# First feed-forward layer: GpSimd normalises one block, and the order of the front's root, copies, logits and softmax steps is changed

**Profiler page.** The page is one execution under the profiler, slowest core; times in us unless marked ns, Lnnn a source line. Parts: engine busy times, 40 slices in busy tenths (PEclk is TensorE's granted clock), DMA queues, the critical chain, the costliest instruction groups (busy, mean ns, idle before and its releaser), DMA issues.

```text
span 1150.7 us, 23627 instructions
## 1 busy us (share of the span) xinstructions
PE 1031.4 (90%) x7535; PEld 561.0 (49%) x7537; DVE 772.6 (67%) x1565; ACT 871.0 (76%) x1250; POOL 460.1 (40%) x675
## 2 busy tenths in 40 slices
PE   8998999978888787998899898989899988999996
PEld 4466999945555121222122222222224568999854
DVE  6898787758996524434254657467768678778866
ACT  4326777735887999999999999999997236777610
POOL 1003666457730423422221323431413335677755
PEclk8999999999998899999999999999999999999998
DMA  8911555445766221020201122120100944566654
GB/s 287 276 55 53 171 167 168 151 124 168 225 201 190 68 69 52 11 65 10 65 10 37 35 69 78 34 70 19 48 1 28 317 144 148 164 189 184 173 173 151
DMA packets 125717, 133.79 MB, mean 116 GB/s; under 512 B 13224, under 2 KB 111888, under 8 KB 125616
## 3 DMA queue, kind: packets, MB, share of 16 engines
q1 hardware_dynamic: 109056, 90.95, 24.9%
q0 software_dynamic: 14448, 39.47, 12.3%
q10 hardware_dynamic: 2112, 2.10, 0.5%
HBM read 80.43 MB, written 52.04 MB: 115 GB/s over the span
## 4 chain that ended last, share of the span: by engine, by line
PE 26%; ACT 24%; issue 15%; DVE 10%; POOL 3%; DVEq 1%; DMA 1%; ACTq 0%; POOLq 0%
ACT wide L2026 23%; PE banks L2398 6%; PE banks L1910 6%; PE banks L2323 4%; PE banks L2410 3%; POOL f_region L1349 2%; PE banks L1884 2%; PE banks L2332 2%; DVE x_res L1603 1%; PE banks L2386 1%; DVE wide L1630 1%; DVEq L2606 1%; PE banks L1924 1%; DVE attn_lines_parts L202 1%; DVE f_xnt L2617 1%
## 5 line engine op out<-in xcount | busy, mean ns | idle before, releaser
L2026 ACT ACTIVATE wide<-banks 128x1536 f32<-128x1536 f32 (+1 forms) x384 | 492.5, 1490 | 4.4 <-PE banks L1884 3.1
L1910 PE MATMUL banks<-wide,attn_attend_v_now 128*32 128x512 f32 (+3 forms) x2560 | 288.2, 541 | 2.4 <-POOL wide L2036 2.2
L2036 POOL TENSOR_SCALAR_AFFINE_SELECT wide<-wide 128x256 f32<-128x256 f32 (+1 forms) x320 | 115.8, 391 | 390.3 <-ACT wide L2026 387.8
L1884 PE MATMUL banks<-attn_attend_q_now,attn_attend_k_now 32*128 32x512 f16 (+3 forms) x1280 | 150.7, 354 | 57.0 <-ACT wide L2026 55.1
L1884 PEld LDWEIGHTS banks<-attn_attend_q_now,attn_attend_k_now 32*128 32x128 f16 x1280 | 38.7, 91 | 292.3 <-ACT wide L2026 247.8
L659 POOL DMA_INDIRECT f_region<-xn_rows,f_token_of x79 | 78.5, 994 | 125.1 <-DVE f_token_of L890 82.6
L2081 DVE COPY sums<-banks 128x512 f32<-128x512 f32 x32 | 22.1, 691 | 135.2 <-PE banks L1910 135.0
L2398 PE MATMUL banks<-f_xnt 128*128 128x128 f32 x752 | 101.5, 278 | 10.1 <-DVE f_more L2624 6.3
L2086 DVE RECIPROCAL below<-below 128x512 f32<-128x512 f32 x32 | 107.3, 3353 | 1.1
L2398 PEld LDWEIGHTS banks<-f_xnt 128*128 128x128 f32 x752 | 91.3, 191 | 15.3 <-ACT f_xnt L2476 9.6
L2506 POOL DMA_INDIRECT last_rows_in<-xn_rows,f_spare x72 | 70.3, 976 | 66.9 <-DVE f_stage L2567 23.7
(11 more groups left out here) (366 smaller groups left out, 1784.4 us busy)
## 6 DMA issues: line engine op xcount, KB each, us to landing
y_half<-f_xnt SPq DMA_DIRECT2D x94, 128.0 KB
y_slots<-wide SPq DMA_DIRECT2D x79, 128.0 KB, 1.7
attn_v<-f_more SPq DMA_DIRECT2D x32, 256.0 KB
attn_attend_v_now<-attn_v SPq DMA_DIRECT2D x32, 256.0 KB, 3.4
x_res<-L_attn_x SPq DMA_DIRECT2D x8, 512.0 KB, 7.7
xn_rows<-f_w_all SPq DMA_DIRECT2D x8, 512.0 KB, 5.1
attn_q<-attn_lines_q_out SPq DMA_DIRECT2D x8, 512.0 KB, 3.5
attn_k<-attn_lines_k_out SPq DMA_DIRECT2D x8, 512.0 KB, 4.1
```

The source lines that it names most:

```text
L1884: last = pe.matmul(score[i % SLOTS][:, j, column:column + columns(u)], k_now[rows, kt * P:(kt + 1) * P], q_now[rows, qc * QW + c0:(qc + 1) ...
L1910: last = pe.matmul(out_bank[qc][rows, c0:QW], v_now[:, kt, rows], probs[:, place, column:column + columns(u)], start=(kt == 0), stop=(u == ...
L2026: act.activation(probs_flat[:, at:at + width_of[i]], score_flat[i % SLOTS][:, 0:width_of[i]], ACT.Exp, scale=SCALE).then_inc(sem.exp_done, 1)
L2036: pool.affine_select(out=part, in_=part, compare_op=ALU.is_ge, fill=0.0, base=0, pattern=[[0, part.shape[1]], [1, P]], channel_multiplier= ...
```

**Starting point.**

- median of 3 runs: 1151.9 us (1151.79 to 1153.61)
- the profiled execution's own time: 1152.4 us
- its span in the profile: 1150.7 us
- granted TensorE clock, mean over the span: 0.982 of full
- busy share: PE, ACT, DVE, POOL: 90%, 76%, 67%, 40%

**Reference program.**

```python
x = L0_attn_x
x = x + 0.5 * ffn(layernorm(x), ...)       # first feed-forward: the change is here
x = x + attention(layernorm(x), ...)
x = x + 0.5 * ffn(layernorm(x), ...)

def layernorm(x):  return (x - mean(x)) / sqrt(var(x) + 1e-5)

def ffn(xf):                               # 4096 tokens, 16 experts in 4 groups
    p = softmax(xf @ gate_w.T)
    s = p + gate_b                         # group score = sum of its best two; keep best 2 groups, then best 2 experts
    y = sum over the 2 experts of p[e] * ((silu(xf@We1[e]+be1[e]) * (xf@We3[e]+be3[e])) @ We2[e] + be2[e])
    z = (silu(xf@ws1+bs1) * (xf@ws3+bs3)) @ ws2 + bs2        # shared expert
    return y + z
```

**Change tried.** GpSimd normalises block 3 (before: ScalarE), after VectorE's first reciprocal. ScalarE takes the second half's root ahead of its copy of block 1, and copies the turned blocks 0 to 4, 6 and 7; VectorE copies block 5 only. TensorE computes the first logits behind block 4 (before: behind block 5) and turns them behind block 5. Its filling products on constants are 48 at the start (before: 42) and 10 behind block 1 (before: 4 behind block 1 and 4 behind block 2). ScalarE's dummy exponential, which brings the table load, stands ahead of the copy of the first logits. The softmax's maximum and subtraction are a function of their own, `shift`, which is called for each half just ahead of the rest of that half's softmax; the order of VectorE's instructions there stays the same.

```diff
-        ACT_BLOCKS, DVE_TURNED = (1, 2, 3), (BLOCKS - 2, BLOCKS - 1)
+        ACT_BLOCKS, POOL_BLOCK, DVE_BLOCKS = (1, 2), 3, (0, 4, 5, 6, 7)
+        ACT_TURNED, DVE_TURNED = (0, 1, 2, 3, 4, 6, 7), 5
 
         def wait_staged(eng, n):
 
             if n in ACT_BLOCKS:
                 eng.wait_ge(sem.act_staged, ACT_BLOCKS.index(n) + 1)
+            elif n == POOL_BLOCK:
+                eng.wait_ge(sem.pool_staged, 1)
             else:
-                eng.wait_ge(sem.staged, sum(m not in ACT_BLOCKS for m in range(n)) + 1)
+                eng.wait_ge(sem.staged, DVE_BLOCKS.index(n) + 1)
+
+        def wait_turned_kept(eng, n):
+
+            if n == DVE_TURNED:
+                eng.wait_ge(sem.dve_xnt_ready, DC)
+            else:
+                eng.wait_ge(sem.xnt_ready, DC * (ACT_TURNED.index(n) + 1))
...
             def logits_of(half):
-                pe.wait_ge(sem.xnt_ready, DC * (HALF, BLOCKS - len(DVE_TURNED))[half])
+                wait_turned_kept(pe, (HALF, BLOCKS)[half] - 1)
                 if half:
-                    pe.wait_ge(sem.dve_xnt_ready, DC * len(DVE_TURNED))
+                    wait_turned_kept(pe, DVE_TURNED)
...
             pe.wait_ge(sem.filled, 1)
-            keep_busy(42)
+            keep_busy(48)
             pe.wait_ge(sem.filled, 2)
             for n in range(BLOCKS):
                 wait_staged(pe, n)
                 if n >= 2:
-                    pe.wait_ge(sem.xnt_ready, DC * (n - 1))
+                    wait_turned_kept(pe, n - 2)
...
                 if n == 0:
                     gate_weights()
-                if n in (1, 2):
-                    keep_busy(4)
-                if n == HALF + 1:
+                if n == 1:
+                    keep_busy(10)
+                if n == HALF:
                     pe.wait_ge(sem.gate_ready, 1)
                     logits_of(0)
-                if n == HALF + 2:
+                if n == HALF + 1:
                     turn_logits(0)
             logits_of(1)
...
             keep_tiles(0)
             normalize(2)
-            keep_tiles(1)
             take_root(1)
-            normalize(3)
-            keep_tiles(2)
-            keep_tiles(3)
-            keep_tiles(4)
-            keep_tiles(5)
+            for n in (1, 2, 3, 4):
+                keep_tiles(n)
+            act.activation(hint[:], s.root[:, 0:1], ACT.Exp)
             keep_logits(0)
-            act.activation(hint[:], s.root[:, 0:1], ACT.Exp)
+            keep_tiles(6)
             take_exp(0)
+            keep_tiles(7)
             keep_logits(1)
             take_exp(1)
...
         def _(pool):
             fill_constants(pool, core, sem.filled)
+            pool.wait_ge(sem.rstd_ready, 1)
+            for t in range(POOL_BLOCK * BT, (POOL_BLOCK + 1) * BT):
+                last = pool.tensor_scalar(stage[:, POOL_BLOCK, t % BT, :], x[:, t, :], s.mean[:, t:t + 1], s.rstd[:, t:t + 1],
+                                          ALU.subtract, ALU.mult)
+            last.then_inc(sem.pool_staged, 1)
             pool.wait_ge(sem.gate_loaded, 16 * 7)
...
             for i in range(HALF, BLOCKS):
                 normalize(i)
-            for i in DVE_TURNED:
-                keep_tiles(i)
+            keep_tiles(DVE_TURNED)
             dve.wait_ge(sem.filled, 2)
...
+            shift(0)
             softmax(0)
+            shift(1)
             softmax(1)
             multiply(0)
```

More of the change, by code:

```diff
@@ L325, in ffn @@
         sem = semaphores(nc, tag, "filled half_ready gate_loaded shared_loaded experts_loaded "
-                         "stat_step var_ready root_ready rstd_ready shift_ready gate_turned gate_ready staged act_staged stage_stored turned "
+                         "stat_step var_ready root_ready rstd_ready shift_ready gate_turned gate_ready staged act_staged pool_staged stage_stored turned "
                          "be_ready widened xnt_ready dve_xnt_ready logits_ready logits_kept logits_turned "
@@ L761, in _, with shift @@
             pairs = region[:, 9 * TILES * E:9 * TILES * E + TILES * G * 6].rearrange("p (q m) -> p q m", m=6)
-            def softmax(half):
+            def shift(half):
                 some = slice(half * HALF * BT, (half + 1) * HALF * BT)
-                wide = slice(half * HALF * BT * E, (half + 1) * HALF * BT * E)
-                groups = slice(half * HALF * BT * G, (half + 1) * HALF * BT * G)
                 of_block = lambda ap: ap[:, some].rearrange("p (b j) -> p b j", j=BT)
@@ L772, in softmax @@
                                   ).then_inc(sem.shifted, 1)
+            def softmax(half):
+                some = slice(half * HALF * BT, (half + 1) * HALF * BT)
+                wide = slice(half * HALF * BT * E, (half + 1) * HALF * BT * E)
+                groups = slice(half * HALF * BT * G, (half + 1) * HALF * BT * G)
                 dve.wait_ge(sem.exp_ready, half + 1)
```

**Estimate beforehand.** The prediction took the second half's chain from root through normalising, turning, copies and second logits to the shared products as the bound. Taking 1.0 us off 1151.9 us, with nothing changing after 100 us, gave 1150.9 us, range 1149.4 to 1152.4.

**After the run.** About level: a run takes 0.18% less time than it did.

| | before | changed |
|---|---|---|
| median of 20 runs | 1152.26 us (1150.54 to 1156.02) | 1150.01 us (1148.03 to 1153.77) |
| ratio, 95% interval | | 0.9982 (0.9974 to 0.9991) |
| the profiled execution's own time | 1152.4 us | 1152.16 us |
| its span | 1150.7 us | 1150.5 us |

The change makes the kernel faster by 0.18%, or 2.1 us (1.0 to 3.0 us by the interval). The two profiled executions differ by 0.2 us only, so the traces have to be read by stages.

The account below looks back on a forecast made before the run.

Parts of the forecast that it names:

- A sooner start of the shared products reaches the gathers undiminished: After the shared products start at 36.09 us, TensorE runs unwaiting until 98.18; a sooner start reaches gathers and end nearly undiminished.
- The root's place gives 1.0 us: In the front, the root at 21.64 us no longer follows block 1's 1.10 us copy; VectorE's normalising ends about 1.0 us sooner.
- The last two copies: Ahead of the second logits, copies of blocks 6 and 7, 2.60 us on VectorE, become 1.1 us each on ScalarE.
- GpSimd takes 2.09 us from ScalarE: Block 3's 2.09 us of normalising leave ScalarE; GpSimd needs about 1.7 us from 13.5 on, at 0.41 us per pass.
- The filling: On TensorE in the front, ten filling products behind block 1 can hold block 2 back by some tenths of a us.
- Softmax and routing: VectorE's first softmax starts three to four us sooner; routing keeps ahead by about 2 us until it waits for shared products.
- Interlock, the way to a slower end: TensorE, ScalarE and VectorE interlock in the front; second logits 2.5 us later, end 1154.4 us; chance of over 0.2% slower 0.07.

**Why the prediction was right in its time and wrong in its reasons.**

The main cause of the gain: the shared expert's products on TensorE start sooner, and they pull everything up to the gathers along. From the first statistics to the first shared product the changed kernel needs 21.04 us, the kernel before 22.78 us. Most of these 1.74 us come from two parts together, GpSimd's normalising of block 3 and the filling that holds TensorE's clock up. These two alone in the kernel before brought the stretch to 21.36 us; with either of them taken out of the changed kernel it was 22.71 and 22.68 us, and the measured time went back to that of the kernel before (ratios 1.0002, 0.9991 to 1.0013, and 0.9999, 0.9988 to 1.0010; the whole change has 0.9982, 0.9974 to 0.9991, so that the intervals of the times just touch or overlap a little, and it is the stretch that tells the kernels apart). The other 0.32 us are shared by the root's new place, the copies, the first logits' and the table load's; the last two were not undone by themselves.

- *The forecast itself.* 1150.9 us with 1149.4 to 1152.4 was forecast; 1150.01 us were measured against 1152.26 us of the kernel before. The direction held; the gain forecast was 1.0 us, the measured one 2.1 us (1.0 to 3.0). The size of the gain is the term that was too small. That the range held is in part luck: the forecast's 1.0 us was made of the root and the last copies, which are worth 0.41 and 0.15 us when undone, and the two parts that carry the gain stood at nothing in the sum. 1149.4 to 1152.4 us also takes in the kernel before, at 1152.26.
- *A sooner start of the shared products reaches the gathers undiminished.* This held best of all: in eight kernels the distance from first shared product to first gather was 64.67 or 64.68 us, while the start moved by up to 2 us. That TensorE runs there without a wait in the trace was the right thing to rest on.
- *The root's place gives 1.0 us.* The prediction held that ScalarE's second square root, taken ahead of its copy of block 1, lets VectorE normalise sooner and that the rest of the front follows. The root does come sooner, and VectorE ended its normalising at 26.0 instead of 27.5 us. But with the root back behind the copy only 0.41 us was lost. The step read the start of one engine's work as the pace of the chain; VectorE moved back by 0.93 us and had about half a microsecond to spare, because TensorE turns the blocks one after the other and ScalarE's copies hold it back. The trace of the kernel before already had it: VectorE's last pass ended at 27.47 us, and TensorE turned block 7 only at 30.46. Its row in the kernel before:

```profile
22.21 5.26 DVE L692 TENSOR_SCALAR f_w_all<-x_res,f_mean,f_rstd 128x256 f32<-128x256 f32 x16
```

- *The last two copies.* The 2.60 us in which VectorE copied blocks 6 and 7 and TensorE's wait ahead of the second logits looked like the price to be saved. With VectorE copying blocks 6 and 7 again, 0.15 us was lost. The wait ahead of the second logits is there after the change too (1.58 us, before 1.47): a copy of the last turned block must stand there, whoever makes it. On ScalarE that copy takes 1.08 of the 1.58 us; an exponential of the first softmax (0.42 us, from 29.52) stands just ahead of it.
- *GpSimd takes 2.09 us from ScalarE.* The prediction named this, since GpSimd now normalises block 3, and gave it no share in the sum. With the other parts in place it was worth 1.67 us. The 0.41 us for a pass was wrong as well: it was read off a pass whose two operands are constants, while the normalising has a mean and an inverse root for each partition. Its passes took 1.21 to 1.39 us and the block was ready at 18.4 us, not 15.2. It is turned only at about 21.5 us, so the miss cost nothing.
- *The filling.* The prediction saw the ten filling products behind block 1 only as something that may hold block 2 back, and said nothing of the 48 ahead of block 0. It left the clock out of the sum, although the kernel before shows eight turns in 1.97 us at 17.43 and in 1.04 to 1.09 us from 26 us on. With the filling put back as before, 1.64 us was lost. Up to 0.66 us of that may be four filling products that then stand behind block 2, in front of block 3's turns, and not the clock; no run separates the two. The Trainium skill's page "TensorE: Matmul & The Clock Gate", section "What's actually happening", says that the throttled clock is the default state and activity lifts it; the granted clock here (0.50 after 2.29 us of idle, 1.00 after 0.83 us) agrees.
- *Softmax and routing.* VectorE's first softmax was to start three to four us sooner; it started 4.67 us sooner (28.07 instead of 32.74). TensorE set the pace up to the gathers all the same.
- *Interlock, the way to a slower end.* As the strongest way to a slower end the prediction named slow passes on GpSimd, and logits and copies that wait for each other. GpSimd's passes did come out slow, but logits and copies did not hold each other up: TensorE's waits between block 2 and the second logits add up to under 2 us, and most of that is the wait for the last copy.

How can undoing one part lose 1.67 us and undoing the other 1.64 us, when there are only 1.74 us to lose? Because the two engines alternate. With ScalarE normalising block 3, TensorE waits for it 1.93 us and the faster clock only makes that wait begin sooner; with the slow clock, ScalarE waits for the turns (0.91 and 0.66 us) and the freed 2.09 us go into those waits. The new filling by itself in the kernel before gave nothing (22.80 us), and everything but the new filling gave 0.10 us (22.68 us).

What is open: how a front that is some 1.4 us sooner shows at the end. With those two parts alone the front was 1.42 us sooner, and the medians were 1151.29 and 1151.83 us with a ratio of 1.0000 (0.9989 to 1.0010), which leaves room for 1.3 us at most; for the whole change 1.74 us lie inside the measured 1.0 to 3.0 us. Behind the gathers single executions drift by as much: from the first gather to the table load at the start of attention the eight traces took 274.33 to 277.16 us. The kernel with the new filling alone had its first gather at 100.59 us and that table load at 374.92; the changed kernel had them at 98.77 and 375.05. No run held the later stages' clock still, so that the whole end gain comes from the front is argued from the traces to 100 us and from the medians, not shown stage by stage.

**What to carry to other kernels.**

Where two engines hand blocks to and fro, price a change by undoing it in thought on *both* engines: freed time counts only if the other engine has none of its own to wait out, and parts that are worth next to nothing without each other (0.02 us lost, 0.10 us gained) can be worth 1.74 us together. Before costing a stage, read the granted clock of that stage, not the mean of the span (0.50 stood inside a mean of 0.982). To judge a part that is worth a thousandth of the time, measure from an event inside the trace to another; the end time scatters by more than that.

**What the runs showed of the hardware.**

GpSimd's passes. Its 128x256 fp32 pass with two constants took 0.40 and 0.41 us; the same shape with two per-partition operands took 1.21 to 1.39 us. The 1.39 us is the first pass, beside VectorE's normalising of block 0; the others ran beside VectorE's statistics. Those aren't the reason for the threefold time: in the kernel before, the pass of 0.41 us at 17.76 ran beside the same statistics (14.96 to 18.97). The passes also differ in their operations (subtract and multiply here, multiply and add there), and no run separates operations and operands. The changed kernel's timeline of GpSimd:

```profile
13.40 5.03 POOL L656 TENSOR_SCALAR f_w_all<-x_res,f_mean,f_rstd 128x256 f32<-128x256 f32 x4 [9.29 <-DVE f_rstd L699]
...
19.27 0.40 POOL L666 TENSOR_SCALAR f_bs<-f_bs 128x256 f32<-128x256 f32 x1
```

VectorE beside GpSimd. While that last pass ran, a tiny operation of VectorE took more than twice its time. The changed kernel's timeline of VectorE:

```profile
19.31 0.39 DVE L163 TENSOR_SCALAR f_mean<-f_mean 128x16 f32<-128x16 f32 x1
```

The same operation in the kernel before:

```profile
19.41 0.17 DVE L163 TENSOR_SCALAR f_mean<-f_mean 128x16 f32<-128x16 f32 x1
```

0.39 against 0.17 us. It ended at 19.70 us, just after GpSimd's pass at 19.67. In all five kernels in which GpSimd normalises it took 0.39 or 0.40 us; in the three others, where GpSimd's last pass is earlier, it took 0.17. VectorE's four passes over block 0 likewise took 1.53 us beside GpSimd's first and 1.38 us without. Its twelve statistics passes did not suffer: 4.00 us beside GpSimd's passes, 4.01 us without. The Trainium skill's page "SBUF — State Buffer", section "Who interferes with whom", names `tensor_scalar` among the VectorE operations that can contend with GpSimd for the port pair that they share; these rows agree.
